# New instruction orders, four PSUM banks by a table, int32 whole turns and a2*b2 on TensorE in a four-layer quaternion attention kernel

## The chip, the cores and the metric

The kernel runs on one core of a Trainium2 chip. The metric is device time in microseconds (us) from start to end of one launch. The kernel before takes 438.68 us (median of 3 runs, 438.47 to 440.57).

## The reference

Two branches are added. The first is a four-layer transformer on x (4 x 512 x 128), whose attention is a product of quaternions; the second is a gated sparse branch on the same x, laid out as 16 blocks of 128 rows.

```python
def _to_quaternion(x):
    p1 = jnp.diff(x, axis=1, prepend=x[:, :1])     # difference along the sequence
    p2 = jnp.roll(x, 1, axis=2)                    # roll over the 16 heads
    p3 = jnp.cos(x)
    return jnp.stack([x, p1, p2, p3], axis=-1)
...
c0 = a0*b0 - a1*b1 - a2*b2 - a3*b3                 # hamilton(q, k), first of four
...
qk = _hamilton(_to_quaternion(q), _to_quaternion(k))
qkv_p = _hamilton(qk, _to_quaternion(v))
out = ifftn(fftn(qkv_p) * spectral_filter).real    # only out[..., 0] is used
x = x + (out[..., 0] * (1 + 0.1 * modulation)) @ pw + pb
h = gelu(layernorm(x) @ fw + fb) @ mw + mb
x = x + h
```

Because only the first part of the second product is used, the kernel needs c0*v0 - c1*v1 - c2*v2 - c3*v3. The second branch computes two softmax scores per row from a small batch-normalised bottleneck, keeps the 32 largest of each, and adds the masked products.

## The kernel before, in words

A unit of work is one batch (512 sequence positions) in one layer: 4 batches x 4 layers = 16 units, and unit n+4 is the same batch one layer later. A unit also carries one 128-row block of the second branch. In a unit the steps are: layer norm 1 (`normalise(n, 1)` on ScalarE), four transposes on TensorE (`t1`), `h1`, a difference along the sequence on POOL (`difference`), three products q, k, v and three products of the difference (`qkv`, `qkv_diff`), the roll over heads by DMA (`roll`, L340 to L348), the cosine (`count_turns`, `round_turns`, L668, `whole_turns`, L838, and `cosine`), the terms of c0 to c3 (VectorE into the four banks `ps_c`, POOL where both operands are in SBUF), the product with v's quaternion (`triple_products`, L920), the filter by four products on TensorE (`spectrum`), its gain, the projection and the addition to x (`add_attention`, L935), layer norm 2, `t2`, four fc products with gelu, the MLP output and its addition (`add_mlp`, L946), and the statistics for layer norm 1 of unit n+4.

The cosine needs its argument inside one turn. ScalarE computes x/2pi + 0.25 in f32, a second ScalarE pass adds 12582912 so that f32 rounds it to a whole number (`round_turns`), and VectorE takes the difference. The c0 term is made of `square_01` (a0*b0 into `prod_00`, a1*b1 into a PSUM bank), `c0_first` (their difference, L871), POOL's `square_23` (a2*b2 and a3*b3, L1122 and L1123) and `sum_23` (L1129), and `c0_second`.

Each engine has its program written out: `slot(at, u)` lists its steps, and `at(lag, step)` writes the step of unit u+lag. The work is software-pipelined over slots, from four units ahead (normalise 1) to the unit that ends. All waits between engines are semaphores. TensorE's products go to two banks used in turn (`ps_rot`, in the order of the list `FILLS`, L395, L447, L454, L470, L481), one for the spectrum and one for projection, second branch and MLP output (`OUTS`); before a bank is written again, TensorE waits for the reader of what stood in it. The last slots of TensorE, ScalarE and VectorE are written out apart: the last unit's fc2, fc3 and second branch use banks of `ps_c`, and `finish` adds x + x_in before the last MLP output is there, so that one VectorE instruction (L965) follows it.

SP issues all DMAs: loads, two rolls per unit (each for q, k and v together, behind all three copies), and at the end of a layer the next layer's fc weights into the one `w_fc` (`next_fc`, L355). The loads, transposes, bottleneck and batch norm of the start stand in `rest_of_start` on each engine, written after a given step of unit 0.

Of the kernel before, what the change touches and what calls it, by code (L numbers as in the profile page):

```python
# [11 lines left out]
BF16 = mybir.dt.bfloat16  # L32
ALU = mybir.AluOpType
ACT = mybir.ActivationFunctionType

P = 128
# [12 lines left out]
ROUND = 12582912.0  # L49
# [30 lines left out]
class Turn:  # L80


    def __init__(self, layer, k):
        self.base, self.k = layer, k
        self.static = isinstance(layer, int)
        self.layer = layer + k // B if k // B else layer
        self.b = k % B
        self.par = k % 2
        self.tiles = slice(T * self.b, T * self.b + T)

    def plus(self, d):
        return Turn(self.base, self.k + d)

    def last(self):
        return self.k == SLOTS - 1

    def exists(self):
        return not self.static or 0 <= self.k < NT // T * LAYERS
# [5 lines left out]
    def count(self, per=1, plus=0):  # L104

        assert self.static or self.k * per + plus > 0
        return self.base * (B * per) + (self.k * per + plus)

    def pairs(self, per, plus=0):

        assert self.static or self.k // 2 * per + plus > 0
        return self.base * (B // 2 * per) + (self.k // 2 * per + plus)
# [7 lines left out]
OUT_READ = {"proj": "x_mid", "ffn1": "acc_made", "mlp": "x_ready"}  # L120
AHEAD = 4

FILL_COUNT = len(FILLS)
assert FILL_COUNT % 2 == 0
SLOTS = B * LAYERS


def step_before(order, stride, name, n):

    names = [x for x, _ in order]  # L130
    at = names.index(name)
    slot = n.plus(-order[at][1])
    for _ in range(SLOTS * len(order)):
        at -= stride
        if at < 0:
            at += len(order)
            slot = slot.plus(-1)
        other = slot.plus(order[at][1])
        if other.exists():
            return names[at], other  # L140
    return None


def build(nc, t, consts, out):
    with ExitStack() as ctx:
# [15 lines left out]
        neg_hartley = sb("neg_hartley", [P, E])  # L161
        eps_tile = sb("eps_tile", [P, T])
# [17 lines left out]
        w_fc = sb("w_fc", [P, FF])  # L180
# [15 lines left out]
        turns = sb("turns", [P, 3, S])  # L196
# [1022 lines left out]
```

## Time and profile before

| | |
|---|---|
| median of 3 runs | 438.68 us |
| profiled execution | 438.41 us, its span 436.6 us |
| VectorE busy | 378.5 us (87%) |
| ScalarE busy | 365.7 us (84%) |
| TensorE busy | 351.5 us (81%) |
| POOL busy | 337.4 us (77%) |

The profile is one execution taken by the hardware profiler. In its names PE is TensorE, PEld its weight loads (which overlap PE), DVE is VectorE, ACT is ScalarE, POOL is GpSimd and SP the engine that issues the DMAs. Two neighbouring instructions of one engine overlap by about 0.1 us in the records, so what one adds to its engine is better read start to start. An f32 product of TensorE appears as two matmul records. A wait is put down to the instruction that ended last before it.

### The profile page before, as it was taken

The numbers are of one execution on the slowest core, as the hardware profiler recorded it, in microseconds if no ns is written. First come the engines' busy times: TensorE is split into PE (matmuls) and PEld (weight loads), VectorE is DVE, ScalarE is ACT, GpSimd is POOL, SyncE is SP. The second block draws the span as 40 slices with busy tenths as digits, with TensorE's granted clock in tenths as the row PEclk, the third lists the DMA queues.
The fourth block names the chain that finished last, engine by engine and source line by source line (L and its number), as shares of the span: only waits on it lengthen the run. The fifth ranks groups of instructions, "written<-read, shape, count | busy, mean of one in ns | idle before, by whom it ended". The sixth has DMA issues, their size and how long they took to land. (4 is left out here: it accounts for less than half of the span.)

```text
span 436.6 us, 6109 instructions
## 1 busy us (share of the span) xinstructions
PE 351.5 (81%) x1436; PEld 195.0 (45%) x1436; DVE 378.5 (87%) x1067; ACT 365.7 (84%) x594; POOL 337.4 (77%) x353
## 2 busy tenths in 40 slices
PE   0665576897988888888979798888888897977876
PEld 0232132372544545363726354454536372635464
DVE  7935887889998999999899999899998989988862
ACT  1498888999898989899999989899989999983532
POOL 3748599789888897979888988889797978896010
PEclk9997888899999999999999999999999999996999
DMA  4255203020302003020303030210203040300001
GB/s 136 74 141 181 73 0 73 2 72 0 75 0 57 17 19 80 0 72 2 73 2 74 0 84 15 47 27 14 59 0 74 0 98 0 74 2 1 24 26 48
DMA packets 10853, 19.81 MB, mean 45 GB/s; under 512 B 1815, under 2 KB 7100, under 8 KB 10818
## 3 DMA queue, kind: packets, MB, share of 16 engines
q1 hardware_dynamic: 10818, 19.43, 17.6%
q8 instruction: 12, 0.20, 0.2%
q14 instruction: 23, 0.19, 0.2%
HBM read 4.74 MB, written 1.05 MB: 13 GB/s over the span
## 5 line engine op out<-in xcount | busy, mean ns | idle before, releaser
L470 PE MATMUL ps_rot<-h,w_fc 128*128 128x512 f32 x124 | 65.6, 632 | 23.9 <-ACT h L589 22.9
L505 PEld LDWEIGHTS ps_out<-w_mlp,hidden 128*128 128x128 f32 x512 | 59.7, 192 | 5.1 <-issue 4.6
L505 PE MATMUL ps_out<-w_mlp,hidden 128*128 128x128 f32 x512 | 59.7, 275 | 0.0
L447 PE MATMUL ps_rot<-h,w_qkv 128*128 128x512 f32 x96 | 54.3, 682 | 4.6 <-ACT h L589 4.2
L589 ACT ACTIVATE hidden<-ps_rot,par_all 128x512 f32<-128x512 f32 x62 | 42.0, 680 | 15.9 <-PE ps_rot L470 15.7
L454 PE MATMUL ps_rot<-h_diff,w_qkv 128*128 128x512 f32 x96 | 48.6, 612 | 6.0 <-ACT quat L589 3.5
L395 PE MATMUL ps_rot<-const,normed 128*128 128x128 f32 x128 | 21.2, 291 | 38.4 <-ACT normed L618 38.4
L618 ACT ACTIVATE normed<-x_stream,shift,rstd 128x128 f32<-128x128 f32 x112 | 45.9, 483 | 4.1 <-POOL shift L1080 4.0
L589 ACT ACTIVATE quat<-ps_rot,par_all 128x512 f32<-128x512 f32 x48 | 32.9, 687 | 16.0 <-PE ps_rot L447 15.9
L1111 POOL TENSOR_TENSOR prod<-quat 128x512 f32<-128x512 f32 x16 | 26.5, 1657 | 24.8 <-DMA quat<-quat 24.8
L491 PE MATMUL ps_spec<-triple,neg_hartley 128*128 128x512 f32 x96 | 45.0, 605 | 0.0
L470 PEld LDWEIGHTS ps_rot<-h,w_fc 128*128 128x128 f32 x124 | 20.6, 196 | 48.0 <-ACT h L589 35.2
L1074 POOL TENSOR_TENSOR rstd<-var_eps,minus_half 128x4 f32<-128x4 f32 x36 | 37.2, 1033 | 2.8
L395 PEld LDWEIGHTS ps_rot<-const,normed 128*128 128x128 f32 x128 | 14.9, 146 | 51.3 <-ACT normed L618 37.6
L1142 POOL TENSOR_TENSOR cross_a<-quat 128x1024 f32<-128x1024 f32 x16 | 37.7, 2354 | 0.0
L920 DVE TENSOR_TENSOR triple<-ps_c,quat 128x2048 f32<-128x2048 f32 x16 | 36.3, 2266 | 0.4
L838 DVE SCALAR_TENSOR_TENSOR frac<-frac,turns 128x1536 f32<-128x1536 f32 x16 | 33.7, 2109 | 2.5 <-ACT frac L668 2.5
L1072 POOL TENSOR_TENSOR var_eps<-meanvar,eps_tile 128x4 f32<-128x4 f32 x36 | 7.2, 200 | 34.3 <-DVE meanvar L777 29.2
L447 PEld LDWEIGHTS ps_rot<-h,w_qkv 128*128 128x128 f32 x96 | 16.2, 204 | 39.1 <-issue 24.6
L589 ACT ACTIVATE h<-ps_rot,par_all 128x512 f32<-128x512 f32 x32 | 24.8, 774 | 9.9 <-PE ps_rot L395 9.9
L589 ACT ACTIVATE quat<-ps_rot 128x512 f32<-128x512 f32 x48 | 28.2, 595 | 2.8 <-PE ps_rot L454 0.6
L491 PEld LDWEIGHTS ps_spec<-triple,neg_hartley 128*128 128x128 f32 x96 | 18.8, 196 | 24.1 <-issue 24.1
(148 smaller groups left out, 966.3 us busy)
## 6 DMA issues: line engine op xcount, KB each, us to landing
quat<-quat SPq DMA_DIRECT2D x16, 720.0 KB
x_in<-in_L_attn_x_dram SPq DMA_DIRECT2D x4, 256.0 KB, 4.2
w_fc<-in_L_attn_fc_w_dram SPq DMA_DIRECT2D x4, 256.0 KB, 6.6
x_stream<-x_norm SPq DMA_DIRECT2D x4, 256.0 KB, 5.0
out_dram<-result SPq DMA_DIRECT2D x4, 256.0 KB, 2.3
w_qkv_raw<-in_L_attn_attn_w_dram SPq DMA_DIRECT2D x1, 768.0 KB, 4.6
quat<-quat SPq DMA_DIRECT2D x16, 48.0 KB
const<-shape_constants_dram SPq DMA_DIRECT2D x1, 400.0 KB, 3.4
```

The lines of the kernel that those rows point to most:

```text
L395: last = pe.transpose(dst[:, i * P:(i + 1) * P], src[:, i], ident)
L447: pe.matmul(bank(name, n), w_qkv[:, j], h1[:, :], start=True, stop=True).then_inc(s[name + "_ps"], 1)
L454: pe.matmul(bank(name, n), w_qkv[:, j], h_diff[:, :], start=True, stop=True).then_inc(s[name + "_ps"], 1)
L470: pe.matmul(room, w_fc[:, k * P:(k + 1) * P], h2[:, :], start=True, stop=True).then_inc(s[name + "_ps"], 1)
L491: last = pe.matmul(ps_spec[:, :], neg_hartley[:, :] if j else hartley, triple[:, j], start=(j == 0), stop=(j == 3))
L505: last = pe.matmul(ps_out[:, i * E:(i + 1) * E], lhs(k, i), w, start=False, stop=(k == len(pieces) - 1), skip_group_check=True)
L589: act.activation(dst, src, func, **how).then_inc(s[name + "_sb"], 1)
L618: last = act.activation(normed[:, which - 1, i], x[:, c], ACT.Identity, scale=rstd[which][:, c:c + 1], bias=shift[which][:, c:c + 1])
L838: stt(frac[:, :], frac[:, :], ROUND, turns[:, :], ALU.subtract, ALU.subtract).then_inc(s["fraced"], 1)
L920: tt(triple[:, :], ps_c[:, :], quat[:, n.par, :, 2], ALU.mult).then_inc(s["tripled"], 1)
L1074: tt(rstd[which][:, c], var_eps[which][:, c], minus_half[:, c], ALU.pow).then_inc(s[f"{name}_rstd"], 1)
L1142: tt(cross_a[:, :], a[:, 1:2].broadcast_to((P, 2, S)), b[:, 2:4], ALU.mult).then_inc(s["crossa_r"], 1)
```

## The change

- Orders: the step lists of all engines are new, with lists of their own for the first two slots; `at(lag, step)` now writes every unit up to u+lag that is not yet written, and the special last slots are gone.
- Banks: a table gives each product one of four banks (rot0, rot1, spec, out), and TensorE waits for the reader of whatever its order put into the bank before.
- Whole turns: ScalarE writes x/2pi + 0.25 into an int32 tile, which rounds it; `round_turns` goes; VectorE computes x * (1/2pi) - turns, and the sine gets a quarter turn as bias.
- a2*b2: since a2 and b2 are the rolls of a0 and b0, a2*b2 is the roll of a0*b0. TensorE multiplies `prod_00` by (identity - rolled identity) into the c0 bank (`c0_base`). `c0_first` and one POOL square go. a1*b1 goes into the SBUF tile `prod_11`, is summed by POOL with a3*b3, and is read by `c1_first` together with `prod_00`.
- Roll: one pair of transfers for each of q, k and v, each behind its own copy, with semaphores of their own; the copies are now in the order v, k, q.
- POOL's and VectorE's steps wait only for the factors they read. `w_fc` holds two layers.
- `exponentials` is split in two steps (`negate_max` apart). `finish` is one form for all units.

```diff
-FILLS = [("t1", 4), ("fc2", 1), ("q", 4), ("v", 4), ("k", 4), ("st", 1), ("fc3", 1), ("lg", 3), ("kd", 4),
-         ("vd", 4), ("t2", 2), ("qd", 4), ("fc0", 2), ("fc1", 2)]
-OUTS = [("proj", 2), ("ffn1", 1), ("mlp", 1)]
+BANKS = {"rot0": ("q", "fc3", "lg", "t2", "fc1",),
+         "rot1": ("t1", "v", "qd", "fc0",),
+         "spec": ("fc2", "kd", "spectrum",),
+         "out": ("proj", "st", "k", "ffn", "vd", "mlp",)}
...
+            def claim(bank, reader, value):
+                if bank in free_when:
+                    pe.wait_ge(*free_when[bank])
+                free_when[bank] = (s[reader], value)
+                return places[bank]
...
+            def c0_base(n):
+                pe.wait_ge(s["p00_r"], n.through())
+                if n.k == 0:
+                    pe.wait_ge(s["less_rolled_made"], 1)
+                else:
+                    pe.wait_ge(s["tripled"], n.through(1))
+                if n.k >= 2:
+                    pe.wait_ge(s["sparsed"], n.through(2))
+                pe.matmul(ps_c[:, 0], less_rolled[:, :], prod_00[:, :], start=True, stop=True).then_inc(s["c0_ps"], 1)
```

TensorE's new slot:

```diff
             def slot(at):
+                at(1, projection)
+                at(3, t1)
+                at(0, fc, 2)
+                at(0, sparse_t)
+                at(3, qkv, 2)
+                at(3, qkv, 1)
+                at(3, qkv, 0)
+                at(0, full_product)
+                at(0, sparse_product)
+                at(3, qkv_diff, 1)
+                at(0, fc, 3)
+                at(3, qkv_diff, 2)
+                at(2, c0_base)
+                at(2, scores)
+                at(3, qkv_diff, 0)
+                at(0, mlp)
+                at(1, t2)
+                at(2, spectrum)
+                at(1, fc, 0)
+                at(1, fc, 1)
```

ScalarE:

```diff
-            def round_turns(n):
-                act.wait_ge(s["turned"], n.through())
-                act.activation(frac[:, :], turns[:, :], ACT.Identity, bias=ROUND).then_inc(s["rounded"], 1)
...
-                act.activation(quat[:, n.par, 3], frac[:, :], ACT.Sin, scale=-TURN).then_inc(s["cosined"], 1)
+                act.activation(quat[:, n.par, 3], frac[:, :], ACT.Sin, bias=quarter_turn[:, :], scale=TURN).then_inc(s["cosined"], 1)
...
+            def slot(at):
+                at(0, gelu, 3)
                 at(3, diff_empty, 2)
                 at(1, normalise, 2)
                 at(3, cosine)
+                at(2, scores_empty)
                 at(3, diff_empty, 0)
+                at(1, exponentials)
+                at(3, place_factors)
                 at(1, h2_empty)
                 at(1, gelu, 0)
                 at(4, normalise, 1)
+                at(2, negate_max)
                 at(1, gelu, 1)
                 at(4, sort_columns)
                 at(4, h1_empty)
+                at(4, ffn_gate)
+                at(1, sparse_empty)
                 at(1, gelu, 2)
                 at(4, qkv_empty, 2)
                 at(4, qkv_empty, 1)
+                at(4, qkv_empty, 0)
                 at(4, count_turns)
+                at(4, diff_empty, 1)
```

VectorE:

```diff
-                stt(frac[:, :], frac[:, :], ROUND, turns[:, :], ALU.subtract, ALU.subtract).then_inc(s["fraced"], 1)
+                stt(frac[:, :], quat[:, n.par, 0], INV_TURN, turns[:, :], ALU.mult, ALU.subtract).then_inc(s["fraced"], 1)
...
-                tt(ps_c[:, 1], ps_c[:, 1], b[:, 1], ALU.mult).then_inc(s["p11_r"], 1)
+                tt(prod_11[:, :], ps_c[:, 1], b[:, 1], ALU.mult).then_inc(s["p11_r"], 1)
...
-                tt(ps_c[:, 0], prod_00[:, :], ps_c[:, 1], ALU.subtract).then_inc(s["c0a_r"], 1)
...
-                tt(ps_c[:, 1, 1:S], ps_c[:, 1, 1:S], prod_00[:, 1:S], ALU.add).then_inc(s["c1a_r"], 1)
+                stt(ps_c[:, 1, 1:S], prod_11[:, 1:S], 1.0, prod_00[:, 1:S], ALU.mult, ALU.add).then_inc(s["c1a_r"], 1)
...
+            def slot(at):
+                at(0, ffn_add)
+                at(2, c1_last)
+                at(1, strike, 2)
+                at(3, whole_turns)
+                at(2, c23_last)
+                at(2, c0_last)
+                at(1, take_top, 3)
+                at(2, triple_products)
+                at(2, take_top, 0)
+                at(0, add_mlp)
+                at(0, finish)
+                at(1, strike, 3)
+                at(0, stats_1)
+                at(2, strike, 0)
+                at(1, keep)
+                at(3, product_11)
+                at(3, product_00)
+                at(2, take_top, 1)
+                at(2, spectrum_gain)
+                at(3, c23_first)
+                at(3, c1_first)
+                at(2, add_attention)
+                at(3, c1_second)
+                at(2, stats_2)
+                at(3, c23_second)
+                at(2, strike, 1)
+                at(3, c1_third)
+                at(2, take_top, 2)
```

POOL and SP:

```diff
-                tt(square23[:, 0], a[:, 2], b[:, 2], ALU.mult)
-                tt(square23[:, 1], a[:, 3], b[:, 3], ALU.mult).then_inc(s["sq23_raw"], 1)
+                tt(square_33[:, :], a[:, 3], b[:, 3], ALU.mult).then_inc(s["sq33_r"], 1)
...
+            def slot(at):
+                at(3, rolled_first)
+                at(3, cross_1b)
+                at(3, square_3)
+                at(0, rstd_1)
+                at(3, product_23)
+                at(3, times_b0)
+                at(3, cross_1a)
+                at(4, difference)
                 at(2, rstd_2)
+                at(3, cross_terms)
+                at(3, sum_with_11)
...
+            def roll(n, j):
+                part, name = "qkv".index(j), j + "_sb"
+                q, r = quat[:, n.par, 0, part], quat[:, n.par, 2, part]
+                sp.wait_ge(s[name], n.through())
+                done = s[f"rolled{j}{n.par}"]
                 sp.dma_start(r[HD:P], q[0:P - HD]).then_inc(done, 16)
                 sp.dma_start(r[0:HD], q[P - HD:P]).then_inc(done, 16)
...
+                for j in "qvk":
+                    at(4, roll, j)
                 at(1, next_fc)
```

## Rows read from the trace of the kernel before

**Rows 1.** The page: busy time of each engine, and the granted clock in 40 slices

```profile
PE 351.5 (81%) x1436; PEld 195.0 (45%) x1436; DVE 378.5 (87%) x1067; ACT 365.7 (84%) x594; POOL 337.4 (77%) x353
...
PEclk9997888899999999999999999999999999996999
```

**Rows 2.** Timeline of VectorE, instruction L920: start, duration, operands

```profile
53.50 2.29 DVE L920 TENSOR_TENSOR triple<-ps_c,quat 128x2048 f32<-128x2048 f32 x1
...
124.56 2.26 DVE L920 TENSOR_TENSOR triple<-ps_c,quat 128x2048 f32<-128x2048 f32 x1
...
361.80 2.26 DVE L920 TENSOR_TENSOR triple<-ps_c,quat 128x2048 f32<-128x2048 f32 x1
...
407.69 2.29 DVE L920 TENSOR_TENSOR triple<-ps_c,quat 128x2048 f32<-128x2048 f32 x1
```

**Rows 3.** Window of ten periods: length, busy PE, PEld, DVE, ACT, POOL, clock, DMA

```profile
124.56:361.75 237.19, 206.91 (x880) 116.02 (x880) 222.22 (x622) 222.34 (x363) 205.88 (x211) 1.00 0.16 38
```

**Rows 4.** Waits in these ten periods: waiter, releaser, us in total, times, longest

```profile
PE ps_rot L395 <- ACT normed L618: 15.2, 10, 1.5
...
POOL prod L1111 <- DMA quat<-quat: 10.5, 10, 1.5
...
ACT quat L589 <- PE ps_rot L447: 6.8, 20, 0.6
...
DVE x_stream L935 <- PE ps_out L505: 6.3, 10, 0.7
...
DVE x_stream L946 <- PE ps_out L505: 3.3, 10, 0.6
...
ACT hidden L589 <- PE ps_rot L470: 3.0, 10, 0.3
```

**Rows 5.** Groups of instructions there: count, busy us, mean ns, idle before them

```profile
L668 ACT ACTIVATE frac<-turns 128x1536 f32<-128x1536 f32 x10 | 14.8, 1482 | 0.0
...
L871 DVE TENSOR_TENSOR ps_c<-prod,ps_c 128x512 f32<-128x512 f32 x10 | 7.0, 696 | 1.3
...
L454 PE MATMUL ps_rot<-h_diff,w_qkv 128*128 128x512 f32 x60 | 29.4, 598 | 0.0
...
L1123 POOL TENSOR_TENSOR square<-quat 128x512 f32<-128x512 f32 x10 | 12.8, 1281 | 0.0
...
L618 ACT ACTIVATE normed<-x_stream,shift,rstd 128x128 f32<-128x128 f32 x80 | 32.7, 483 | 0.0
...
L672 ACT ACT_TABLE_LOAD x10 | 12.8, 1283 | 0.2
```

**Rows 6.** Timelines of VectorE and POOL where whole_turns meets POOL's sum

```profile
213.88 2.20 DVE L838 SCALAR_TENSOR_TENSOR frac<-frac,turns 128x1536 f32<-128x1536 f32 x1
...
213.19 1.27 POOL L1129 TENSOR_TENSOR sum<-square 128x512 f32<-128x512 f32 x1
...
71.24 1.74 DVE L838 SCALAR_TENSOR_TENSOR frac<-frac,turns 128x1536 f32<-128x1536 f32 x1
...
71.31 2.79 POOL L1129 TENSOR_TENSOR sum<-square 128x512 f32<-128x512 f32 x1
```

**Rows 7.** Timeline of SP's queue: the two roll issues of one unit

```profile
208.88 0.83 SPq L347 DMA_DIRECT2D quat<-quat  x1
209.75 0.65 SPq L348 DMA_DIRECT2D quat<-quat  x1
```

**Rows 8.** Timelines at the start: ScalarE, TensorE, VectorE, idle before and its releaser

```profile
24.40 1.48 ACT L668 ACTIVATE frac<-turns 128x1536 f32<-128x1536 f32 x1
...
27.00 1.10 PE L454 MATMUL ps_rot<-h_diff,w_qkv 128*128 128x512 f32 x2 [1.84 <-ACT quat L589]
...
40.10 0.15 DVE L829 TENSOR_TENSOR bn_sc<-bott,bn_sc 64x1 f32<-64x1 f32 x1 [4.05 <-POOL bn_sc L1175]
```

**Rows 9.** The chain that ended last, in order of time: start, us, what

```profile
419.98 3.57 PE ps_out L505 x32
...
433.14 0.69 DVE result L965
```

More of the change, by code:

```diff
@@ L270, in build, with run_slots @@
         fc_w_dram = t["L0_attn_fc_w"]
-        def run_slots(engine, slot, rest_of_start=None, after=None):
-            def write(u):
+        def run_slots(first, second, slot):
+            done = {}
+            for k in range(-AHEAD, SLOTS):
                 def at(lag, step, *args):
-                    if u.plus(lag).exists():
-                        step(u.plus(lag), *args)
-                        if u.static and u.k + lag == 0 and (step, *args) == after:
-                            rest_of_start()
-                slot(at, u)
-            for k in range(-AHEAD, SLOTS):
-                write(Turn(0, k))
+                    for unit in range(done.get((step, args), 0), min(k + lag, SLOTS - 1) + 1):
+                        step(Turn(unit), *args)
+                        done[step, args] = unit + 1
+                order = {-AHEAD: first, 1 - AHEAD: second}.get(k, slot)
+                order(at)
+            assert all(units == SLOTS for units in done.values())
         block = ctx.enter_context(nc.Block())
@@ L581, in _ @@
+            run_slots(first, second, slot)
         @block.scalar
@@ L1017, in slot, with first @@
-            def slot(at, u):
-                if u.plus(2).last():
-                    at(0, finish)
-                    at(2, strike, 2)
-                    at(2, take_top, 3)
-                    at(2, strike, 3)
-                    at(2, keep)
-                    at(1, add_mlp)
-                    at(2, ffn_add)
-                    return
+                tt(x, room("ffn", i)[:, E:2 * E], branch[:, p], ALU.add).then_inc(s["acc_made"], 1)
+            def first(at):
+                at(4, whole_turns)
+                rest_of_start()
+                at(4, product_00)
+                at(4, product_11)
+                at(4, c23_first)
+                at(4, c1_first)
+                at(4, c1_second)
+                at(4, c1_third)
+                at(4, c23_second)
+                at(4, c1_last)
+                at(4, c23_last)
@@ L1052, in slot @@
                 at(3, stats_2)
[L1053 removed]
                 at(4, c23_last)
                 at(3, take_top, 2)
[L1057 removed]
+            def slot(at):
+                at(0, ffn_add)
[26 more added lines that the diff above has]
+                at(2, take_top, 2)
+            run_slots(first, second, slot)
         @block.gpsimd
```

522 lines of the change are left out of this document (242 added, 280 removed).

## The prediction, made before the change was timed

> **What bounds the kernel now.** I read the page first, for the busy shares and TensorE's clock [rows 1]. All four engines lie between 77 and 87%, so no one of them explains the time, and from slice 10 on the granted clock is full (2.4 GHz) but for one slice: TensorE's clock is no lever in the middle. The 16 units of work follow each other in slots, so I next looked up one instruction that runs once per unit, the product `triple` (L920), to get the spacing [rows 2]. It starts at 53.50 for unit 0, at 124.56 for unit 3 and at 361.80 for unit 13: ten periods in 237.2 us, 23.72 us each. The end follows 28.9 us after the last start (407.69 to 436.6). The time is thus start 53.5, then 354.2 for 15 intervals, then 28.9.
>
> The windows over these ten periods [rows 3] give busy time per period: VectorE 22.22, ScalarE 22.23, TensorE 20.69, POOL 20.59. Two engines are within 1.5 us of the period. The waits in the same stretch [rows 4] say what fills that 1.5. ScalarE stands 0.68 us per period for the q, k and v products of TensorE, 0.30 for an fc product, and the rest is short gaps. VectorE stands 0.63 for the projection and 0.33 for the MLP output, and about 0.5 for results of its own. TensorE stands 1.5 for ScalarE's normalised rows alone. So ScalarE and TensorE hand one loop back and forth, VectorE is close behind, and both ScalarE and VectorE must get shorter for the period to fall.
>
> **The change part by part.**
> *Whole turns in int32.* `round_turns` goes: 1.48 us on ScalarE by its row, some 1.40 start to start since neighbours overlap by about 0.1 [rows 5]. That is the largest term: ScalarE needs 22.23 - 1.40 = 20.83. `whole_turns` stays one instruction of 1536 columns with two SBUF operands, `count_turns` now writes int32. No row shows either with an int32 operand. From below: nothing is saved, as count and columns stay. From above: a second pass, 1.74 on VectorE and 1.40 on ScalarE. I take zero: the nearest rows are the same two instructions in f32, with as many columns and bytes [rows 5, 6].
>
> *a2*b2 by TensorE.* `c0_first` goes (0.70, and 0.13 of idle ahead of it for its own engine's result, together 0.73 start to start) [rows 5]; its place is taken by `c0_base`, one f32 product of 128x512, which the trace shows as two records, 2 x 0.49 start to start, about 1.0 us [rows 5]. TensorE then needs 20.69 + 1.0 = 21.7. POOL loses one of the two squares, 1.28: 19.3. The new waits: `c0_base` waits for `prod_00`; behind it on TensorE are the scores, the last difference product and the MLP. `prod_00` is written some 10 us earlier by the round below, so I cost it at nothing; if that cover went, the MLP and with it `add_mlp` would be late by the same amount. POOL's `sum_with_11` waits for `prod_11`, also written well ahead, and is the last in POOL's slot.
>
> *The operand that moves.* `prod_11` is now in SBUF, so `c1_first` reads two SBUF operands where L876 read one in PSUM. What that costs, `whole_turns` shows [rows 6]: begun at 213.88 while POOL's sum ran from 213.19 to 214.46, it took 2.20; begun at 71.24 ahead of POOL's sum it took 1.74, and that sum took 2.79 in place of 1.27. Whoever is first holds the other off. So `c1_first` costs from nothing to one POOL instruction (1.27, or 2.35 behind the wide product), and POOL then loses its 0.6. POOL is at work most of the period, so I take the mean remainder of a 1.27 instruction, 0.5, near the 0.45 that `whole_turns` pays each time. The Trainium skill, SBUF — State Buffer, section "SBUF: two separate sides", states this as an exclusive lock between a VectorE instruction with two SBUF inputs and a GpSimd one that reads SBUF, held for the whole instruction; the trace agrees (2.20 against 1.74), and by this rule the move speaks against the change: without it the sum below would be 0.5 us per period better.
>
> *VectorE's new need:* 22.22 - 0.70 + 0.5 (c1_first) + 0.3 (what is left of its own-result gaps) = 22.3, with bounds 21.8 (no meeting with POOL) and 23.0 (a full POOL instruction each time).
>
> *The orders and the four banks.* They don't shorten work, they move waits. On ScalarE the q, k and v copies still follow TensorE one by one (about 1.0 per product against 0.6 per copy), and the fc and transposes waits have no reason to go: 20.83 + 1.1 to 1.5 = 21.9 to 22.3 for the ScalarE loop. On VectorE `add_attention` now has c23_first and c1_first between `spectrum_gain` and itself, and `add_mlp` comes after `triple` instead of ahead of it, so the 0.63 and 0.33 should be covered. I went once round ScalarE's new order, counting start to start from the end of normalise_1 of unit n+4: transposes and h1 until 1.5; TensorE gives v, k and q at 2.8, 3.8 and 4.8 (fc2 stands ahead of them); q's copy ends at 5.5, count_turns at 7.1 (its own result costs 0.17), kd, fc3's gelu and vd at 8.9, normalise_2 at 10.5 (4 x 0.4) [rows 5], the table load and cosine at 13.2, scores and qd at 14.0, exponentials with their table at 16.1, placed factors at 17.65, h2 at 18.4, table and fc0's gelu at 20.3, the next normalise_1 at 21.9. In that round each bank is read at least 0.2 us before its next product; the tightest are the sparse transpose behind `add_attention` and the product vd behind `ffn_add`, where TensorE, and all that is queued behind it, now waits for VectorE. Late next: VectorE itself. Period forecast: **22.3**.
>
> *Roll in three transfers.* Six issues in place of two on SP's queue, all behind q's copy, which comes last now; one issue takes 0.83 and 0.65 [rows 7], so k's pair is issued some 4.5 us after q. POOL waits 1.05 per period for the roll in the kernel before [rows 4]; q alone is a third of the bytes and should come earlier, and k's part is wanted only after rstd_1, over 10 us later. Cost nothing; with POOL at 19.3 + 0.6 there are 2 us of cover. Without it, each microsecond of late roll would move the crossed terms. Behind the rolls in SP's queue is only next_fc, which loads two layers ahead; the second w_fc load at the start stands ahead of the x_stream copies, which the first add_attention wants only after the first `triple`: nothing.
>
> *Start.* `round_turns` at 24.40 stood ahead of the copies that free the banks for the last difference product (27.00) and so ahead of conv and the gate chain, whose end (VectorE stood 4.05 us for it until 40.10) releases the first slot [rows 8]. Four banks and 1.40 less move this by 1.4 to 2.5. `c0_base` now stands ahead of unit 1's k and q products at a low clock (about 1.7). I take -1.2 for the first `triple` and -0.5 for the next.
>
> *End.* The special last slots go. The last unit's fc2 and fc3 used ps_c, its x + x_in was added before the MLP came, and only one VectorE instruction followed (433.14, 0.69) [rows 9]. Now add_mlp and finish follow each other (+0.7), the exponentials of unit 15 with their table load stand between norm and h2 (2.1, part of it hidden by the MLP of unit 14, 3.57, which still stands ahead of the transposes) and the sparse transpose stands ahead of fc3. Sum +1.5; the last interval gets 0.5 shorter, since no whole_turns stands in it: +1.0.
>
> *Sum,* against the profiled execution (span 436.6, 438.41 with what lies around it, the median of the runs is 438.68): 14 intervals x (23.72 - 22.3) = 19.9; 438.4 - 19.9 - 1.7 + 1.0 = 417.8. I predict 418.
>
> **The rivals.**
> *A: the waits stay.* If VectorE's 0.96 for TensorE stays on top of 22.3, the period is 23.2 and the time 438.4 - 14 x 0.5 - 0.7 = 431. For it: TensorE is now at 21.7 and has an extra product ahead of the MLP; against it: add_mlp has moved behind `triple`.
> *B: better.* c1_first meets a free port and the ScalarE loop is not above it: 21.8, or 438.4 - 26.9 - 0.7 = 411. TensorE's 21.7 stops it there.
> *C: slower, int32.* If the int32 operand makes VectorE read `turns` in a second pass, VectorE gets 1.74 more per unit in the one engine that has no room: 418 + 16 x 1.74 = 446. The point from which it decides is (438 - 418) / 16 = 1.3 us per `whole_turns`. Against it: the same columns, the same two operands.
> *D: the gain is eaten elsewhere,* as the banks hand each wait to a VectorE reader: period 23.6, 437.
>
> **How the numbers follow.** Forecast (412 to 425) 0.56, B and below 0.14, A (425 to 436) 0.18, D 0.04, C 0.08. Range 408 to 430: it takes in VectorE's bounds (21.8 to 23.0, or 411 to 428) with the start and the end on either side and leaves out C, D and the upper part of A. A measurement of this kernel tells about 0.5% from no change. Faster by more than that 0.88, within 0.04, slower 0.08.
>
> **What would show it.** Right: `triple` spaced 22.3 us; ScalarE busy 20.8 per period and VectorE 21.9 to 22.3 with less than 0.5 us for TensorE; no second ScalarE pass over 1536 columns; whole_turns between 1.7 and 2.3; c1_first between 0.7 and 1.9, mean near 1.2; c0_base at 2 x 0.5; the last `triple` to the end about 30.4. Wrong: whole_turns above 3 (C); VectorE idle for TensorE by 0.9 (A); POOL waiting for the roll by more than 2 us per unit; a clock below full in the middle.

## The result, and the profile after

The changed kernel takes **434.72 us** (median of 6 runs, 433.39 to 435.91) against 438.58 for the kernel before in the same sessions: a ratio of 0.991, 95% interval 0.989 to 0.994. It is faster by 3.9 us, a fifth of the 20.6 us forecast. The profiled execution took 434.04 us, its span is 431.9 us.

The page of the kernel after, busy time and granted clock; it answers to [rows 1]:

```profile
PE 357.4 (83%) x1468; PEld 203.6 (47%) x1468; DVE 375.9 (87%) x1051; ACT 344.8 (80%) x579; POOL 332.1 (77%) x340
...
PEclk9968889699999999999999999999999999999999
```

ScalarE lost 20.9 us of work (365.7 to 344.8), much as forecast, and nearly none of it reached the span. The timeline of VectorE after, `triple` (now L922), answers to [rows 2]:

```profile
55.04 2.29 DVE L922 TENSOR_TENSOR triple<-ps_c,quat 128x2048 f32<-128x2048 f32 x1 [0.19 <-issue]
...
77.71 2.27 DVE L922 TENSOR_TENSOR triple<-ps_c,quat 128x2048 f32<-128x2048 f32 x1
...
124.47 2.27 DVE L922 TENSOR_TENSOR triple<-ps_c,quat 128x2048 f32<-128x2048 f32 x1
...
146.95 2.27 DVE L922 TENSOR_TENSOR triple<-ps_c,quat 128x2048 f32<-128x2048 f32 x1
...
170.68 2.27 DVE L922 TENSOR_TENSOR triple<-ps_c,quat 128x2048 f32<-128x2048 f32 x1
...
380.09 2.27 DVE L922 TENSOR_TENSOR triple<-ps_c,quat 128x2048 f32<-128x2048 f32 x1
...
399.88 2.27 DVE L922 TENSOR_TENSOR triple<-ps_c,quat 128x2048 f32<-128x2048 f32 x1
```

Eleven periods from 124.47 to 380.09 give 23.24 us each, where 22.3 was forecast and 23.72 was before. Set against the kernel before, stretch by stretch:

| stretch | before | after | forecast change | measured change |
|---|---|---|---|---|
| first `triple` | 53.50 | 55.04 | -1.2 | +1.5 |
| first to second | 21.50 | 22.67 | -0.5 | +1.2 |
| 13 intervals to the 15th | 309.5 | 302.4 | -18.5 | -7.1 |
| 15th to the end of the span | 52.1 | 51.8 | -0.4 | -0.3 |
| sum | 436.6 | 431.9 | -20.6 | -4.7 |

The end came out as forecast in its sum, but not in its halves: the last interval is 3.4 shorter and the rest 3.1 longer (32.0 us from the last `triple` on, where 30.4 was forecast). That they cancel is luck. The loop gave 7.1 of 18.5, and the start lost 2.7 where it should have gained 1.7. Where the loop stands is in the window of the eleven periods and the waits in them, after (columns as in [rows 3] and [rows 4]):

```profile
124.47:380.09 255.62, 232.75 (x994) 134.94 (x993) 243.24 (x673) 229.74 (x388) 223.86 (x221) 1.00 0.14 37
```

```profile
PE ps_rot L358 <- ACT normed L587: 16.5, 11, 1.7
...
ACT L558 <- PE ps_rot L425: 13.9, 11, 1.3
...
DVE branch L1005 <- PE ps_out L482: 9.4, 11, 1.1
...
ACT quat L558 <- PE ps_rot L407: 4.4, 22, 0.2
```

Busy per period: VectorE 22.11, TensorE 21.16, ScalarE 20.89, POOL 20.35, none of them 23.24. Two waits stand out. VectorE waits 0.86 per period (9.4 / 11) at L1005, `ffn_add`, for TensorE's product of the second branch (L482, `sparse_product`); before, it waited there for 0.2 us in ten periods. ScalarE waits 1.26 (13.9 / 11) for TensorE at L425, the product fc, and the waiting instruction has no output tile: it is a table load. The group of table loads at that line, first before, then after:

```profile
L589 ACT ACT_TABLE_LOAD x10 | 12.8, 1283 | 0.2
```

```profile
L558 ACT ACT_TABLE_LOAD x11 | 14.1, 1283 | 13.9 <-PE ps_rot L425 13.9
```

As many loads per unit, each as long, but before they had no wait ahead of them. The timeline of ScalarE after, one slot:

```profile
152.69 0.58 ACT L652 ACTIVATE ps_c<-quat 128x512 f32<-128x512 f32 x1
153.21 0.76 ACT L558 ACTIVATE h<-ps_rot,par_all 128x512 f32<-128x512 f32 x1
155.22 1.28 ACT L558 ACT_TABLE_LOAD   x1 [1.26 <-PE ps_rot L425]
156.52 0.69 ACT L558 ACTIVATE hidden<-ps_rot,par_all 128x512 f32<-128x512 f32 x1
157.10 1.64 ACT L587 ACTIVATE normed<-x_stream,shift,rstd 128x128 f32<-128x128 f32 x4
```

`h` is copied last ahead of the gelu of fc0, which needs a product of that very `h`. The load is not done while ScalarE waits: it begins only when the product that its gelu waits for has ended, so wait and load add up. `normalise_1` follows, and TensorE stands for it (L358, 1.5 per period).

The mean of 23.24 hides something. From 124.47 on, `triple` comes after 22.48, 23.73 and 23.50 us, and so on between 22.5 and 24.0, while this load keeps a beat of 23.2 to 23.3:

```profile
132.02 1.28 ACT L558 ACT_TABLE_LOAD   x1 [1.26 <-PE ps_rot L425]
...
178.43 1.28 ACT L558 ACT_TABLE_LOAD   x1 [1.26 <-PE ps_rot L425]
```

So ScalarE and TensorE keep the beat, and VectorE moves to and fro inside it.

### The profile page after: what moved, and what is told of

It reads as the page before. It is cut to its first block, busy times and chain, and to the rows that moved or that the text cites. A ratio compares the mean times of both kernels' runs of the same rounds, so it can differ in the third digit from the quotient of the medians.

```text
span 431.9 us, 6237 instructions
## 1 busy us (share of the span) xinstructions
PE 357.4 (83%) x1468; PEld 203.6 (47%) x1468; DVE 375.9 (87%) x1051; ACT 344.8 (80%) x579; POOL 332.1 (77%) x340
## 3 DMA queue, kind: packets, MB, share of 16 engines
HBM read 4.74 MB, written 1.05 MB: 13 GB/s over the span
## 4 chain that ended last, share of the span: by engine, by line
PE 33%; ACT 28%; issue 12%; DVE 6%; POOL 1%; ACTq 1%; DMA 0%; SPq 0%; DVEq 0%; POOLq 0%
ACT normed L587 8%; PE ps_rot L425 7%; PE ps_rot L407 6%; ACT quat L643 4%; ACT L694 4%; ACT h L558 3%; PE ps_out L407 3%; ACT ps_c L651 3%; PE ps_out L414 2%; PE ps_spec L414 2%; PE ps_spec L444 2%; PE ps_spec L425 2%; PE ps_out L457 2%; ACT expd L694 2%; PE ps_rot L358 2%
## 5 line engine op out<-in xcount | busy, mean ns | idle before, releaser
L358 PE MATMUL ps_rot<-const,normed 128*128 128x128 f32 x128 | 21.4, 293 | 41.2 <-ACT normed L587 35.4
L425 PE MATMUL ps_rot<-h,w_fc 128*128 128x512 f32 x96 | 47.9, 607 | 5.5 <-ACT h L558 5.3
L1166 POOL TENSOR_TENSOR cross_a<-quat 128x1024 f32<-128x1024 f32 x16 | 43.7, 2728 | 0.0
L407 PE MATMUL ps_rot<-h,w_qkv 128*128 128x512 f32 x64 | 35.8, 642 | 5.5 <-ACT h L558 4.8
L558 ACT ACT_TABLE_LOAD x16 | 20.5, 1283 | 22.9 <-PE ps_rot L425 22.8
L558 ACT ACTIVATE hidden<-ps_rot,par_all 128x512 f32<-128x512 f32 x48 | 32.6, 682 | 7.7 <-PE ps_rot L425 6.7
L1132 POOL TENSOR_TENSOR prod<-quat 128x512 f32<-128x512 f32 x16 | 27.0, 1690 | 13.3 <-issue 10.4
L840 DVE SCALAR_TENSOR_TENSOR frac<-quat,turns 128x1536 f32<-128x1536 f32 x16 | 37.0, 2313 | 0.0
L358 PEld LDWEIGHTS ps_rot<-const,normed 128*128 128x128 f32 x128 | 15.1, 148 | 45.3 <-ACT normed L587 25.4
L922 DVE TENSOR_TENSOR triple<-ps_c,quat 128x2048 f32<-128x2048 f32 x16 | 36.3, 2270 | 0.2 <-issue 0.2
L425 PEld LDWEIGHTS ps_rot<-h,w_fc 128*128 128x128 f32 x96 | 16.9, 189 | 31.3 <-ACT h L558 16.5
L1172 POOL TENSOR_TENSOR cross_b<-quat 128x512 f32<-128x512 f32 x16 | 20.4, 1275 | 12.3 <-ACT quat L643 12.3
L558 ACT ACTIVATE quat<-ps_rot,par_all 128x512 f32<-128x512 f32 x32 | 22.0, 686 | 8.3 <-PE ps_rot L407 8.3
L643 ACT ACTIVATE quat<-frac,quarter_turn 128x1536 f32<-128x1536 f32 x16 | 25.2, 1576 | 1.7 <-DVE frac L840 1.6
```

What stands on the lines that cost most here:

```text
L358: last = pe.transpose(dst[:, i * P:(i + 1) * P], src[:, i], ident)
L407: pe.matmul(bank(name, n), w_qkv[:, j], h1[:, :], start=True, stop=True).then_inc(s[name + "_ps"], 1)
L425: pe.matmul(bank(name, n), w_fc[:, n.layer % 2, k * P:(k + 1) * P], h2[:, :], start=True, stop=True).then_inc(s[name + "_ps"], 1)
L558: act.activation(dst, src, func, **how).then_inc(s[name + "_sb"], 1)
L643: act.activation(quat[:, n.par, 3], frac[:, :], ACT.Sin, bias=quarter_turn[:, :], scale=TURN).then_inc(s["cosined"], 1)
L840: stt(frac[:, :], quat[:, n.par, 0], INV_TURN, turns[:, :], ALU.mult, ALU.subtract).then_inc(s["fraced"], 1)
```

## The experiments

Ratios are against the kernel before, from runs on the same chip. "Period" is the mean spacing of `triple` over ten or eleven periods of the middle. Edits are to the changed kernel unless said otherwise. Differences between two experiments are differences of medians, in part from different chips; one under some 2 us is not read as a gain.

**1. The table load ahead of the wait.** A gelu of one column that waits for nothing is put ahead of the gelu of fc0, so that the load stands ahead of the semaphore.

```diff
                 name = f"fc{k}"
+                if k == 0:
+                    act.activation(table_warm[:, :], quarter_turn[:, :], ACT.Gelu)
                 empty(hidden[:, k], name, filled(name, n), ACT.Gelu, ...)
```

> A Gelu of one column on ScalarE ahead of the wait for fc0, so that the table load no longer stands behind that wait. Theory T (ScalarE and TensorE hand a loop round: the table load of 1.28 us begins only when fc0 is there, after 1.26 us of idle in every unit, and that sets the period of 23.24): the period falls by 1.26 less 0.2 for the small instruction, to 22.2; VectorE's own need of about 22.4 then sets it, so 22.4 and a time of 434.7 - 14 x 0.8 = 423. Rival V (VectorE with its wait for POOL at c1_first is the bound, the ScalarE idle is only slack): period 23.2, time within 2 us of 434.7. Rival P (TensorE, 21.2 us busy per period and standing for ScalarE's rows, is the bound): no change either.

Measured: **425.24 us** (423.83 to 425.37), ratio 0.968, interval 0.964 to 0.972; span 423.0, period 22.51. Its timeline of ScalarE:

```profile
174.36 0.76 ACT L559 ACTIVATE h<-ps_rot,par_all 128x512 f32<-128x512 f32 x1
175.14 1.28 ACT L667 ACT_TABLE_LOAD   x1
176.43 0.20 ACT L667 ACTIVATE table_warm<-quarter_turn 128x1 f32<-128x1 f32 x1
176.54 0.67 ACT L559 ACTIVATE hidden<-ps_rot,par_all 128x512 f32<-128x512 f32 x1
```

The load begins 0.02 us after `h`, the gelu 2.18 after the start of `h` in place of 3.31. One instruction more per unit, and 9.5 us less. VectorE's busy share of the eleven periods is now 244.23 of 247.64 us:

```profile
123.96:371.60 247.64, 235.70 (x993) 134.52 (x992) 244.23 (x672) 232.10 (x399) 228.85 (x221) 1.00 0.14 38
```

So VectorE is all but full in this version, at 22.2 busy of 22.5, and its 0.86 of waiting for the second branch in the changed kernel was slack, not cause.

**2. `c1_first` with one operand in PSUM.** Theory T says that VectorE is not the bound of the changed kernel, rival V that the lock at `c1_first` costs it the time. The instruction reads PSUM as in the kernel before, but what stands there is a1, so the factor b1 is left out of c1: this kernel and that of experiment 3 do not compute the result and serve only to time the operand.

```diff
-  stt(ps_c[:, 1, 1:S], prod_11[:, 1:S], 1.0, prod_00[:, 1:S], ALU.mult, ALU.add)...
+  tt(ps_c[:, 1, 1:S], ps_c[:, 1, 1:S], prod_00[:, 1:S], ALU.add)...
```

> c1_first reads the placed factor a1 from PSUM in place of prod_11 from SBUF, so that only one of its operands is in SBUF; c1 is then computed from a1 in place of a1*b1, which leaves that factor out of c1. c1_first should fall from 1.53 to 0.69 us and the wide POOL product behind it from 2.82 to 2.35. Theory T: the 0.84 us become VectorE idle ahead of the second branch's addition, period stays 23.2, time 434.7 within 2. Rival V (VectorE is the bound): period 22.4, time 423.

Measured: 434.24 us (433.59 to 435.14), ratio 0.990, interval 0.986 to 0.994; period 23.23 against 23.24. Groups of the changed kernel, then of this one, and its waits:

```profile
L876 DVE SCALAR_TENSOR_TENSOR ps_c<-prod 128x511 f32<-128x511 f32 x11 | 16.8, 1525 | 0.0
...
L1166 POOL TENSOR_TENSOR cross_a<-quat 128x1024 f32<-128x1024 f32 x11 | 31.0, 2816 | 0.0
```

```profile
L876 DVE TENSOR_TENSOR ps_c<-ps_c,prod 128x511 f32<-128x511 f32 x11 | 7.6, 687 | 0.0
...
L1166 POOL TENSOR_TENSOR cross_a<-quat 128x1024 f32<-128x1024 f32 x11 | 26.1, 2369 | 0.0
```

```profile
DVE branch L1005 <- PE ps_out L482: 16.8, 10, 1.8
...
ACT L558 <- PE ps_rot L425: 13.9, 11, 1.3
```

`c1_first` gets 0.84 us shorter and POOL's wide product 0.45, and the period does not move: VectorE's wait for the second branch grows from 0.86 (9.4 / 11) to 1.68 (16.8 / 10) per period. The two instructions do hold each other off, and that was not the bound. V falls. In the changed kernel the meeting looks like this, from the timelines of POOL and VectorE: `c1_first` begins while POOL's `times_b0` runs, and the wide product begins while `c1_first` runs.

```profile
156.50 1.26 POOL L1139 TENSOR_TENSOR prod<-quat 128x512 f32<-128x512 f32 x1
...
156.80 1.51 DVE L876 SCALAR_TENSOR_TENSOR ps_c<-prod 128x511 f32<-128x511 f32 x1
...
157.72 2.81 POOL L1166 TENSOR_TENSOR cross_a<-quat 128x1024 f32<-128x1024 f32 x1
```

**3. Both edits together.**

> Both edits of the two runs before (c1 again without the factor b1). Theory T: with the table load early the loop of ScalarE and TensorE is 22.2, VectorE's need is 22.4 less 0.84 = 21.6, so the period is 22.2 and the time 434.7 - 14 x 1.04 = 420, some 3 us under the table load alone. Rival V: 21.6 or below, 411, as VectorE alone decides. If the wait at c1_first costs nothing even then: as the table load alone, 423.

Measured: **421.3 us** (421.04 to 421.36), ratio 0.960, interval 0.955 to 0.964; period 22.07. With the load out of the way the same edit to `c1_first` is worth 3.9 us (425.24 to 421.3), where alone it was worth 0.5 with overlapping runs.

**4. The start: POOL's two instructions for `less_rolled` later.** Timelines of POOL and TensorE of the changed kernel show them ahead of the first difference:

```profile
22.04 0.44 POOL L1196 TENSOR_TENSOR less_rolled<-const 128x120 f32<-128x120 f32 x1
22.44 1.32 POOL L1197 TENSOR_TENSOR less_rolled<-const 128x8 f32<-128x8 f32 x1
23.72 1.03 POOL L1106 TENSOR_TENSOR h_diff<-h 128x511 f32<-128x511 f32 x1
```

```profile
24.81 2.08 PE L414 MATMUL ps_spec<-h_diff,w_qkv 128*128 128x512 f32 x2 [3.89 <-POOL h_diff L1106]
```

```diff
-            pool.wait_ge(s["const_in"], 16)
-            tt(less_rolled[:, HD:E], ...)
-            tt(less_rolled[:, 0:HD], ...)...
...
                 at(4, difference)
+                pool.wait_ge(s["const_in"], 16)
+                tt(less_rolled[:, HD:E], ...)
+                tt(less_rolled[:, 0:HD], ...)...
```

> The two POOL instructions that build the matrix (0.44 and 1.32 us, at 22.04) are moved behind the first difference. If they explain the late start, the first difference begins at 22.1 in place of 23.7, the difference products follow 1.6 us earlier and at least in part at the full clock, and the first triple product comes 1.5 to 2.5 us before 55.04; the time falls by as much, to about 432.7. Rival: the start is held by c0_base and the copies of unit 1, and the first triple stays within 0.3 us of 55.0.

Measured: 432.94 us (432.27 to 435.47), ratio 0.988, interval 0.983 to 0.992; first `triple` at 52.95 in place of 55.04, the period 23.24 as it was. The gain in time is not clear of the noise: the range overlaps with the changed kernel's (433.39 to 435.91), and so do the intervals of the ratios. The same product in this kernel's timeline, and the window of 23 to 29 us of both kernels, the changed one first:

```profile
23.71 1.13 PE L414 MATMUL ps_spec<-h_diff,w_qkv 128*128 128x512 f32 x2 [1.18 <-POOL h_diff L1106]
```

```profile
23.00:29.00 6.00, 4.19 (x5) 1.85 (x6) 3.34 (x2) 1.12 (x3) 3.10 (x4) 0.50 0.56 147
```

```profile
23.00:29.00 6.00, 4.59 (x22) 2.87 (x22) 3.75 (x2) 5.57 (x6) 5.82 (x5) 1.00 0.47 125
```

The two records of the product take 1.13 in place of 2.08: TensorE had stood 3.89 us ahead of them in the changed kernel, and its granted clock in these 6 us was 0.50 (1.2 GHz); here it had stood 1.18, and the clock was 1.00 (2.4 GHz). Not all of that is the edit. The three products ahead of the standing ended 1.6 us later here (22.52 against 20.91), so part of the shorter standing, and with it perhaps the clock, belongs to this one execution.

**5. int32 whole turns alone, in the kernel before.** Is the pass over 1536 columns worth what the forecast took it for? The edit to the kernel before (the sine gets its quarter turn as bias, as in the changed kernel):

```diff
-        turns = sb("turns", [P, 3, S])
+        turns = sb("turns", [P, 3, S], I32)
...
-            def round_turns(n): ...
...
-                at(4, round_turns)
...
-                stt(frac[:, :], frac[:, :], ROUND, turns[:, :], ALU.subtract, ALU.subtract)...
+                stt(frac[:, :], quat[:, n.par, 0], INV_TURN, turns[:, :], ALU.mult, ALU.subtract)...
```

> The kernel before with the int32 whole turns alone: its orders, banks, a2*b2 and roll stay. Theory T (in the kernel before the first gelu found its product long there, so the table load followed at once; there the ScalarE loop loses the whole pass of 1.4): the ScalarE loop falls from 23.72 to 22.3, VectorE with its 22.2 busy and some waits for TensorE sets about 22.8; time 438.7 - 14 x 0.9 - 1.4 = 425, well under the changed kernel, so that the new order gave back what the pass had brought. Rival: before is bound elsewhere (VectorE with its waits, 23.7): time within 3 us of 438.7, and the new order brought the 4 us.

Measured: 439.09 us (437.22 to 443.67), ratio 1.001, interval 0.997 to 1.005; period 23.70. **A miss**: nothing moved. Its waits and one line of its ScalarE:

```profile
ACT quat L591 <- PE ps_rot L456: 13.5, 20, 1.1
```

```profile
213.58 0.60 ACT L591 ACTIVATE quat<-ps_rot 128x512 f32<-128x512 f32 x1 [1.06 <-PE ps_rot L456]
```

1.35 us per period (13.5 / 10) of waiting for the difference products stands where `round_turns` stood; before, it was 0.03 (0.3 us in ten periods). In the kernel before the pass lay beside TensorE's products, and without it ScalarE waits for them. What did bound the kernel before stays open: no run here takes it apart.

**6. A second pass put back into the changed kernel.** One more ACTIVATE of 1536 columns ahead of `count_turns`, written to `frac`, which `whole_turns` waits for.

```diff
+  act.activation(frac[:, :], quat[:, n.par, 0], ACT.Identity, bias=0.25, scale=INV_TURN)...
   act.activation(turns[:, :], quat[:, n.par, 0], ACT.Identity, bias=0.25, scale=INV_TURN)...
```

> The changed kernel with one more ScalarE pass over 1536 columns (into frac, which whole_turns then overwrites) ahead of count_turns in each unit, as long as round_turns was. In the kernel before, taking that pass out changed nothing (439.1 against 439.3), since ScalarE then stood 1.32 us longer for TensorE's products kd and vd. If the new order has moved the pass onto the loop, all but 0.2 us of 1.39 shows: period 24.4, time 434.7 + 15 x 1.2 = 453. If the pass lies beside TensorE's products here too, the period stays at 23.2 to 23.5 and the time below 440: then neither the int32 step nor the pass it removed was worth anything in either kernel.

Measured: 447.58 us (446.47 to 449.25), ratio 1.021, interval 1.015 to 1.027; period 24.14, 0.90 above the changed kernel. In the new order 0.9 of the pass's 1.4 us shows, in the old one nothing. The size was expected larger.

**7. The order alone.** `h2_empty` goes ahead of `place_factors`, which then lies between `h` and the gelu of fc0, as the exponentials and `place_factors` did in the kernel before.

```diff
                 at(1, exponentials)
-                at(3, place_factors)
                 at(1, h2_empty)
+                at(3, place_factors)
                 at(1, gelu, 0)
```

> In ScalarE's slot h2_empty is written ahead of place_factors (1.54 us) in place of behind it, nothing else. Theory T: fc0 is now bound by the spectrum ahead of it on TensorE rather than by h2, ScalarE's wait ahead of the table load falls from 1.26 to about 0.6, the period to about 22.6 and the time to 434.7 - 14 x 0.6 = 426; VectorE may then wait a little for the placed factors, which come 0.67 later. Rival (the wait moves, the sum of ScalarE's waits stays): 23.2 and 434.7.

Measured: **426.2 us** (424.88 to 427.36), ratio 0.971, interval 0.966 to 0.976; period 22.51. The wait ahead of the load is halved:

```profile
ACT L558 <- PE ps_rot L425: 6.5, 11, 0.6
```

Two edits with nothing in common but that they shorten the way through wait and load, one by an added instruction, one by an order, give the same period. That it is the same to 0.01 says less: VectorE is busy 22.2 us per period in experiment 1 and 21.6 here (238.04 / 11), so the two need not stand at the same bound.

**8. Experiment 1, the start of experiment 4, and `add_attention` ahead of `c1_first`,** to take `c1_first` out of the way of POOL's wide product.

```diff
                 at(3, c23_first)
-                at(3, c1_first)
                 at(2, add_attention)
+                at(3, c1_first)
```

> Three edits that keep the result: the one-column Gelu ahead of fc0's wait (period 22.51 with it alone, VectorE without idle), the matrix built behind the first difference (1.8 us alone), and add_attention written ahead of c1_first on VectorE, so that c1_first begins 0.6 later, near the end of the POOL instruction it waits for. If the wait at c1_first goes with its phase (0.84 now, of which 0.6 would go), VectorE needs 22.0, ScalarE's loop 22.05: period 22.1 and time 425.2 - 1.8 - 14 x 0.4 = 418. If POOL shifts along and c1_first waits as long as before: 22.5 and 423.5.

Measured: **423.01 us** (421.27 to 425.05), ratio 0.963, interval 0.958 to 0.968: the lowest median of the kernels that compute the whole result, but not shown to be faster than experiment 1 (0.964 to 0.972, overlapping runs). The period is 22.54 against 22.51. In the profiled executions the first `triple` is 1.6 earlier than in experiment 1 (53.98 against 55.59), the fourth only 0.15 (123.81 against 123.96), and the spans are 422.9 and 423.0: what the start gained was lost again within three units. Groups and a wait of this kernel:

```profile
L879 DVE SCALAR_TENSOR_TENSOR ps_c<-prod 128x511 f32<-128x511 f32 x11 | 8.0, 725 | 0.0
...
L914 DVE TENSOR_TENSOR ps_c<-ps_c,cross 128x1024 f32<-128x1024 f32 x11 | 13.6, 1233 | 13.5 <-POOL cross L1183 13.5
```

`c1_first` now meets nothing of POOL (0.725 against 1.525), and VectorE now waits 1.23 (13.5 / 11) for POOL's crossed terms: the wait has moved, not gone.

**9 and 10. POOL makes a1*b1 for its own sum,** so that VectorE's copy can stay in PSUM and `c1_first` has one SBUF operand with the whole result computed. The new POOL instruction stands behind `cross_terms`. Experiment 9 is with the one-column gelu, experiment 10 with the order of experiment 7, both with the later `less_rolled`.

```diff
-  tt(prod_11[:, :], ps_c[:, 1], b[:, 1], ALU.mult)...
+  tt(ps_c[:, 1], ps_c[:, 1], b[:, 1], ALU.mult)...
...
+            def pool_11(n):
+                tt(prod_11[:, :], a[:, 1], b[:, 1], ALU.mult)...
```

> With the one-column Gelu and the matrix built later, POOL computes a1*b1 for its own sum (one more instruction of 1.27 us), VectorE's a1*b1 stays in PSUM, and c1_first again reads one operand in SBUF: the result is kept and the meeting at c1_first is gone. If VectorE's need was the bound of the period of 22.51, it falls to that of the run with c1_first on PSUM, 22.07, and the time to 421.3 - 1.8 = 419.5; POOL has 20.4 + 1.27 = 21.7 of work in 22.07. If POOL has no room, VectorE waits for its crossed terms or its sum and the period is 22.5 or more, the time 424 or more.

> The same with h2_empty ahead of place_factors in place of the one-column Gelu. With the meeting at c1_first VectorE set 22.5 in both forms; without it the ScalarE loop decides: here it still has 0.6 us of wait for fc0 ahead of the table load, so 22.4 to 22.6, time 423 to 425, some 4 us above the form with the one-column Gelu. If the two come out alike, fc0's wait was slack.

Measured: 437.06 us (433.95 to 439.7), ratio 0.996, interval 0.993 to 1.000, and 438.13 us (435.74 to 439.4), ratio 0.999, interval 0.996 to 1.002; periods 23.53 and 23.49. Waits of experiment 9:

```profile
DVE ps_c L896 <- POOL sum L1158: 12.7, 9, 1.5
...
DVE ps_c L913 <- POOL cross L1188: 11.1, 9, 1.2
```

A wait of experiment 10:

```profile
ACT L558 <- PE ps_rot L425: 16.9, 11, 1.8
```

VectorE stands for POOL's sum and for its crossed terms: at this place of its order POOL has no room for the 1.27 more, though it is busy only 21.65 of 23.51 us. No other place was tried. In experiment 10, which was expected at 423 to 425, ScalarE waits 1.5 us per period (16.9 / 11) ahead of the load; in experiment 9 nothing waits ahead of the load and the gelu behind it waits 0.9 (9.6 / 11). The two periods agree, so here the wait ahead of the load is slack.

**11 and 12. POOL's `times_b0` ahead of `rstd_1`,** to end the crossed terms earlier, in experiment 8's kernel, and (12) the same with the order of experiment 7 in place of the one-column gelu.

```diff
                 at(3, square_3)
+                at(3, times_b0)
                 at(0, rstd_1)
                 at(3, product_23)
-                at(3, times_b0)
```

> The run with the one-column Gelu, the matrix built later and add_attention ahead of c1_first (423.0, period 22.52), and times_b0 (1.23 us) written ahead of rstd_1 on POOL, which stood idle there for 1.22 us per period. In that run c1_first no longer waited (0.72), but whole_turns took the port just ahead of POOL's second crossed term, and c23_last waited 1.23 us for it. If this is the same wait moved on, POOL is 1.2 us earlier at the crossed terms, VectorE's wait goes, ScalarE's loop of 22.05 decides: 423.0 - 14 x 0.4 = 417. If instead a new meeting of c1_first or whole_turns with POOL takes its place: 22.3 to 22.5, 420 to 423.

> The same with h2_empty ahead of place_factors in place of the one-column Gelu, orders alone. If fc0's wait of 0.6 ahead of the table load, left in that form, is on the loop once VectorE is free, the period is 22.4 and the time 3 to 6 us above the form with the one-column Gelu; if VectorE or POOL still decide in both, the two are within 1.5 us of each other.

Measured: 424.33 us (422.39 to 425.38), ratio 0.967, interval 0.960 to 0.974, and 424.26 us (422.8 to 426.15), ratio 0.966, interval 0.960 to 0.972. Groups of experiment 11:

```profile
L879 DVE SCALAR_TENSOR_TENSOR ps_c<-prod 128x511 f32<-128x511 f32 x11 | 20.4, 1854 | 0.0
...
L1153 POOL TENSOR_TENSOR sum<-square,prod 128x512 f32<-128x512 f32 x11 | 30.6, 2786 | 0.0
```

`c1_first` meets a POOL instruction again (1.854), and POOL's sum meets VectorE (2.786 against 1.267 in experiment 8). The periods are 22.47 and 22.58, and nothing is won over experiment 8; 417, or 420 to 423, was expected of experiment 11.

## Why the prediction was wrong, step by step

**The step that failed** is in the walk round ScalarE: "h2 at 18.4, table and fc0's gelu at 20.3". It puts load and gelu (1.9 us) right behind `h`, as if TensorE's product of `h` were there by then. It is 1.26 late, and the load does not fill that time. The walk's 21.9 and 1.26 make 23.2; measured 23.24. Experiment 1 takes that wait away and nothing else (-9.5 us), experiment 7 halves it by an order (-8.5 us), experiment 2 shows that the rival explanation, the lock, moves nothing while it stands. In the kernel before the exponentials and `place_factors` lay between the copy of `h` and this gelu, so no row of it showed the cost. But its waits did show that TensorE's product begins only with that copy, 1.51 us of standing in each unit:

```profile
PE ps_rot L470 <- ACT h L589: 15.1, 10, 1.5
```

With this row, which the prediction left out, and the 1.0 per product that it used itself, the wait could have been added up beforehand. A page bears on the load: the Trainium skill, ScalarE: Activation LUTs, section "What ACT_TABLE_LOAD costs", gives about 1283 ns for the load, which every trace here shows, and some 1380 ns of drain besides, 2.66 us per switch. In experiment 1 the load begins 0.02 us after the instruction ahead of it and the next one 1.29 after its start, so a switch cost 1.3 us here, and the measurement decides.

**What the loop would have been without it** fits the forecast in its size. The need of VectorE, 22.3 (21.8 to 23.0): the period of experiment 1 is 22.51 with VectorE busy 22.2. The loop of ScalarE, 21.9 to 22.3: with the wait ahead of the load and the meeting at `c1_first` both gone (experiment 3) the period is 22.07. Luck has a part in VectorE's 22.3, as two of its terms were too low: `c1_first` (below), and `whole_turns`, which the sum left as it was and which takes 2.50 in experiment 1 in place of 2.19. What gave that back I did not find.

**The term "round_turns goes, 1.40 less"** was read wrongly for the kernel before. I took ScalarE's busy time and its waits as a loop in which each microsecond less counts. Experiment 5 shows that 1.32 of the 1.40 turns into a wait for TensorE. In the new order the same pass costs 0.9 (experiment 6).

**The start** failed in both halves. "-1.2" became +1.5: the two instructions for `less_rolled` on POOL's queue, new in the change, were not counted, though they stand ahead of the difference, whose products I had named on the start's path. The first `triple` comes 2.1 us earlier without them (experiment 4, one profiled execution of each), partly by TensorE's clock; 1.4 of it are left in the span (430.5 against 431.9). With them moved the first `triple` is 0.55 ahead of the kernel before in place of 1.2. "-0.5" for the next interval became +1.2, with `less_rolled` moved too (22.85); `c0_base` ahead of unit 1's products may be its cause, which I did not try.

**`c1_first`**: 0.5 was taken from a range of nothing to 1.27. Measured it is 0.84 (1.525 against 0.687), and POOL's wide product is held off by 0.45 (2.816 against 2.369). The mechanism was right, the mean too low, since the two meet in every unit of the middle and not at random. It is off the path in the changed kernel and worth 3.9 us once the load stands ahead of the wait (experiment 3). The Trainium skill, SBUF — State Buffer, section "SBUF: two separate sides", has the loser of the lock blocked for the whole instruction; the groups agree: 0.725 when `c1_first` meets nothing, 1.525 and 1.854 when it meets POOL.

**Right:** the int32 operand costs nothing. `count_turns` takes 1.483 with int32, where the f32 pass over as many columns took 1.482 [rows 5]. `whole_turns` takes 1.75 to 1.85 where it meets nothing of POOL (1.74 before [rows 6]); its mean of 2.34, against 2.19 before, is that of more meetings. The groups of the changed kernel:

```profile
L840 DVE SCALAR_TENSOR_TENSOR frac<-quat,turns 128x1536 f32<-128x1536 f32 x11 | 25.7, 2335 | 0.0
...
L636 ACT ACTIVATE turns<-quat 128x1536 int32<-128x1536 f32 x11 | 16.3, 1483 | 0.9
```

VectorE's waits for the projection and for the MLP went, as forecast; the 0.86 for the second branch is a new one that the forecast did not have. The roll in three transfers adds no wait: POOL's idle time ahead of the first product on rolled rows fell from 1.05 [rows 4] to 0.47 per period (5.2 us in the eleven, group of L1132).

**Mis-sized, without weight:** `c0_base` was put at 1.0 and takes 0.86 start to start (166.81 to 167.67); TensorE's need rose by 0.47, and I did not find the rest.

**The rivals.** The time fell into the stretch of A (425 to 436) and VectorE waits 0.86 for TensorE, near A's 0.96, but that is luck: it is another product than the two that A named, and experiment 1 refutes the mechanism, as the wait vanishes with ScalarE's. In sum it was D, the gain eaten elsewhere, but not by the banks. C is refuted by the groups above.

## What to carry to other kernels

When an order is rewritten, look at each instruction that needs a new table and ask what it waits for: in every unit here the load ahead of fc0's gelu waited with it. Put an instruction of one column that waits for nothing, or other work, between the last instruction of the old table and the input that comes late. An instruction taken from an engine is worth its time only if the trace shows nothing of another engine ending beside it; busy time plus waits is not a loop. Count every one-time instruction that a change adds to a queue at the start.

## What the runs showed that I had not expected

A table load stands behind the wait of the activation that it serves (1.26 idle, then 1.28 load, eleven times of eleven), though it needs nothing of the data. And the same wait costs 9.5 us in the changed kernel and nothing that shows in experiment 10, where it is 1.5 us per unit and VectorE stands for POOL.

At the start, two POOL instructions of 1.68 us together (22.04 to 23.72) stand ahead of the first `triple`, which came 2.1 earlier without them. In between TensorE's granted clock was 0.50 after it had stood 3.89 us, and 1.00 after 1.18; how much of the 2.1 is the clock's, the runs do not show.

VectorE and POOL, which I had costed as meeting at random, meet in a pattern. `c1_first` met `times_b0` and the wide product in every unit from 110 us to 367 us of the changed kernel; `whole_turns` met POOL in seven of the eleven units of the window (2.49 to 2.81 us) and not in the other four (1.75 to 1.85). The four `triple` that come after 22.5 us are those behind these four. An order that freed `c1_first` (experiment 8) left VectorE waiting for POOL's crossed terms, and the next (11) put the meeting back on `c1_first` and on POOL's sum.
